# Causal mask of the decay matrix: four GpSimd selects per head replaced by a third matmul into the same PSUM bank

**Profile.** The page is one execution under the profiler, slowest core; times in us unless marked ns, Lnnn a source line. Parts: engine busy times, 40 slices in busy tenths (PEclk is TensorE's granted clock), DMA queues, the critical chain, the costliest instruction groups (busy, mean ns, idle before and its releaser), DMA issues.

```text
span 2119.5 us, 40259 instructions
## 1 busy us (share of the span) xinstructions
PE 1965.7 (93%) x13890; PEld 1601.6 (76%) x13890; DVE 1196.7 (56%) x2128; ACT 929.4 (44%) x2955; POOL 826.8 (39%) x1212
## 2 busy tenths in 40 slices
PE   5799999999999999999999999999998699999999
PEld 3687878787888878787878787888878575757474
DVE  5656565665666656656565665665665434443433
ACT  2455454546364545455454646364544421212121
POOL 1254554646363636455454646363635100000000
PEclk8899999999999999999999999999999899999999
DMA  2011111111010101011111111010104411213010
GB/s 96 16 36 26 32 37 22 32 27 36 19 40 20 40 15 40 20 35 27 28 37 22 33 26 40 15 41 18 40 15 146 135 45 54 76 38 92 30 50 20
DMA packets 220094, 85.40 MB, mean 40 GB/s; under 512 B 138321, under 2 KB 204241, under 8 KB 219281
## 3 DMA queue, kind: packets, MB, share of 16 engines
q1 hardware_dynamic: 220048, 84.83, 15.7%
HBM read 57.28 MB, written 27.53 MB: 40 GB/s over the span
## 4 chain that ended last, share of the span: by engine, by line
PE 61%; issue 16%; DVE 16%; ACT 3%; POOL 2%; DMA 1%; DVEq 0%; ACTq 0%; POOLq 0%; SPq 0%
PE bank L550 26%; PE bank L856 4%; DVE kT L1400 3%; PE bank L803 3%; PE bank L668 3%; PE bank L820 3%; PE bank L797 2%; DVE t L1474 2%; PE bank L819 2%; PE bank L813 2%; DVE tT L1472 2%; DVE tT L1463 2%; PE bank L760 2%; PE bank L771 2%; POOL pT L1727 2%
## 5 line engine op out<-in xcount | busy, mean ns | idle before, releaser
L550 PE MATMUL bank<-x_hi,w_hi 128*128 128x512 f32 x1024 | 426.1, 416 | 22.3 <-DVE w_lo L1347 12.0
L550 PE MATMUL bank<-x_lo,w_hi 128*128 128x512 f32 x1024 | 405.4, 396 | 0.0
L550 PE MATMUL bank<-x_hi,w_lo 128*128 128x512 f32 x1024 | 405.2, 396 | 0.0
L550 PEld LDWEIGHTS bank<-x_hi,w_hi 128*128 128x128 f32 x1024 | 193.4, 189 | 73.3 <-issue 16.4
L550 PEld LDWEIGHTS bank<-x_hi,w_lo 128*128 128x128 f32 x1024 | 193.2, 189 | 40.1
L550 PEld LDWEIGHTS bank<-x_lo,w_hi 128*128 128x128 f32 x1024 | 193.9, 189 | 31.5
L1400 DVE SCALAR_TENSOR_TENSOR qT<-bank,cw,qT 128x511 f32<-128x511 f32 (+2 forms) x192 | 143.4, 747 | 83.6 <-ACT qT L1039 79.0
L1400 DVE SCALAR_TENSOR_TENSOR vT<-bank,cw,vT 128x511 f32<-128x511 f32 (+2 forms) x192 | 143.2, 746 | 51.5 <-ACT vT L1039 47.0
L1834 POOL TENSOR_TENSOR rstd<-ve,mhalf 128x1 f32<-128x1 f32 x32 | 17.4, 543 | 389.9 <-DVE ve L1577 389.9
L1198 ACT ACTIVATE o_tmp<-bank 128x128 f32<-128x128 f32 x256 | 67.4, 278 | 218.4 <-PE bank L820 218.4
L1802 POOL TENSOR_TENSOR o_rstd<-o_ms,minus_half 128x4 f32<-128x4 f32 x64 | 70.5, 1101 | 220.4 <-DVE o_ms L1495 220.4
(11 more groups left out here) (223 smaller groups left out, 4717.4 us busy)
## 6 DMA issues: line engine op xcount, KB each, us to landing
w_raw<-in_w_heads SPq DMA_DIRECT2D x64, 256.0 KB, 2.8
o_d<-og SPq DMA_DIRECT2D x64, 256.0 KB, 2.6
o_raw<-o_d SPq DMA_DIRECT2D x16, 1024.0 KB, 6.1
x_in<-in_x SPq DMA_DIRECT2D x16, 256.0 KB, 3.0
blkN_d<-nT SPq DMA_DIRECT2D x64, 64.0 KB, 2.0
t<-blkT_d SPq DMA_DIRECT2D x64, 64.0 KB, 2.4
wo_raw<-in_w_out SPq DMA_DIRECT2D x4, 1024.0 KB, 8.2
x_res<-in_x SPq DMA_DIRECT2D x16, 256.0 KB, 2.8
```

The costliest lines, as they stand in the source:

```text
L550: last = mm(bank[bk][:, :], w[:, kind % 2, d, :], xx[:, d, b * S:(b + 1) * S], start=(n == 0), stop=(n == 3 * ND - 1))
```

**Starting point.**

| | before |
|---|---|
| median of 3 runs | 2117.27 us (2116.85 to 2121.35) |
| the profiled execution | 2121.35 us, span 2119.5 us |
| TensorE busy (matmul) | 1965.7 us, 93% of the span |
| VectorE busy | 1196.7 us, 56% |
| ScalarE busy | 929.4 us, 44% |
| GpSimd busy | 826.8 us, 39% |
| mean granted TensorE clock | 0.984 |
| chain that ended last | PE 61%, issue 16%, DVE 16%, ACT 3%, POOL 2% |

**Reference program.**

```python
qkv = silu(causal_conv(layernorm(x) @ Wqkv));  q, k = l2norm(q), l2norm(k)
g = -exp(A_log) * softplus(x @ Wa + dt_bias);  beta = sigmoid(x @ Wb)
def step(M, inp):                      # scan over 512 tokens
    q_t, k_t, v_t, b_t, g_t = inp
    M = M * exp(g_t)
    Mk = einsum('bhd,bhdv->bhv', k_t, M)
    M = M + einsum('bhd,bhv->bhdv', k_t, (v_t - Mk) * b_t)
    return M, einsum('bhd,bhdv->bhv', q_t, M)
```

**Change tried.** The sum of the decays gets a third matmul, identity times a tile that holds -30000 where i > t and 0 elsewhere, broadcast over the four batches; exp then gives zero there. The four selects on `pT` and the wait for them are gone. Two more constant tiles are made at the start.

```diff
+MASKED = -30000.0
     ident = sb("ident", [P, P])
+    ident_r = sb("ident_r", [P, P], F32R)
     tri = sb("tri", [P, P])
     after_r = sb("after_r", [P, P], F32R)
     ones_r = sb("ones_r", [P, P], F32R)
+    neg_r = sb("neg_r", [P, P], F32R)
...
-    masked = sem("masked")
...
                     mm(bank[3][:, :], after_r[:, :], hi, start=True, stop=False)
-                    mm(bank[3][:, :], after_r[:, :], lo, start=False, stop=True).then_inc(decay_mm, 1)
+                    mm(bank[3][:, :], after_r[:, :], lo, start=False, stop=False)
+                    mm(bank[3][:, :], ident_r[:, :], neg_r[:, :].unsqueeze(1).to_broadcast([P, B, P]),
+                       start=False, stop=True).then_inc(decay_mm, 1)
...
                         dve.wait_ge(nT_done, 4 * h + 4)
-                    dve.wait_ge(masked, 4 * h + c + 1)
                     tt(pT[:, :, c, :], grid(5 + 2 * (c % 2)), pT[:, :, c, :], ALU.mult).then_inc(pT_done, 1)
...
             triangle(ident[:, :], ALU.not_equal, 1.0, 0.0, 1, -1)
+            chain(nc.gpsimd.tensor_copy(ident_r[:, :], ident[:, :]))
...
             chain(nc.gpsimd.tensor_copy(after_r[:, :], mask[:, :]))
+            triangle(mask[:, :], ALU.is_ge, MASKED, 0.0, -1, 1)
+            chain(nc.gpsimd.tensor_copy(neg_r[:, :], mask[:, :]))
...
-                pool.wait_ge(nT_done, 4 * h + 4)
-                hold(pool, "pool")
-                for c in range(NC):
-                    nc.gpsimd.affine_select(out=pT[:, :, c, :], in_=pT[:, :, c, :], compare_op=ALU.is_ge, fill=0.0, base=0,
-                                            pattern=[[0, B], [1, P]], channel_multiplier=-1).then_inc(masked, 1)
                 pool.wait_ge(gam_done, 4 * h + 4)
```

**Estimate beforehand.** TensorE was taken to bound the kernel nearly everywhere, VectorE in short stretches including each head's first 18 us. Selects give back 0; matmuls add 0.4 us x 16 heads, about 6.4 us: 2123.5 us, range 2117 to 2131.

**Effect.** Change in run time: +0.64%.

| | before | changed kernel |
|---|---|---|
| median of 7 runs | 2118.13 us (2116.85 to 2122.89) | 2130.90 us (2129.05 to 2138.05) |
| ratio | 1 | 1.0064, 95% interval 1.0047 to 1.0082 |
| span of the profiled execution | 2119.5 us | 2132.9 us |
| TensorE busy | 1965.7 us | 1988.0 us |
| GpSimd busy | 826.8 us | 790.2 us |

The change costs 12.8 us, about twice the 6.4 us of the prediction's sum.

A forecast was written before the change was run, and what follows sets the result against it.

The forecast's parts named there:

- the prediction's sum: Whole kernel: added matmuls delay the chain to VectorE by 0.4 us a head, times 16, about 6.4 us.
- Removing the selects gives nothing: GpSimd's four selects on `pT`: 2.40 us with 3.6 us of slack, so their 64 executions give back 0.
- Half of the added matmuls hide in waits, and the other half delays each head by 0.4 us: Start of each head: chunks 2 and 3 disappear in TensorE's waits; the delay taken is 0.4 us of 0.92 us work.
- chunk 1's exp and GpSimd's next product: First stage of a head: both start when TensorE releases them, behind two new matmuls, 0.46 us later; `gt` is the product.

**Why the prediction missed by half, and what the change really cost.**

**Removing the selects gives nothing: right.** The prediction held that the four selects on GpSimd end 3.6 us before VectorE reads their result. With the selects taken out and nothing added the kernel took 2120.07 us against 2119.71 us, ratio 0.9997 (0.9988 to 1.0007).

**Half of the added matmuls hide in waits, and the other half delays each head by 0.4 us: right, with 0.46 us measured.** With the third matmul in chunks 2 and 3 alone the kernel was at 0.999 (0.9981 to 1.0) of the time before, and the head stayed at 98.9 us. With it in all four chunks the shortest heads took 99.4 us: 0.46 us more, two spacings of 0.23 us, for chunks 0 and 1. TensorE's waits for `k_tok` shrank by 3.7 and 3.4 us and swallowed the rest of the 14.7 us of added work. The prediction named chunk 1's exp and GpSimd's next product as the operations that the added matmuls hold up, and the trace agrees: the exp waited 1.37 us instead of 0.93 for TensorE, the product 0.68 us instead of 0.24. Which share is chunk 0's and which chunk 1's was not run apart.

**The step that failed: 16 heads times the steady delay is the whole cost.** The sum of 16 x 0.4 = 6.4 us had no term for TensorE's clock. Measured are 12.8 us, in two parts. The larger one is the steady delay, 16 x 0.46 = 7.4 us, a little above the 0.4 us a head of the sum. The other, some 5.4 us, was put at nothing: TensorE's granted clock falls to 0.50 of full speed (1.2 GHz) at the end of a head, behind an idle gap of 2.66 us, and it does so more often in the changed kernel. The gap is there with and without the change, but in the profiled executions the clock fell at 2 of the 15 boundaries between heads before and at 8 with the change. That both parts are needed shows in executions of equal mean granted clock (0.983): there the two kernels are 7.2 us apart (median spans of 2120.6 and 2127.8 us), the steady delay alone, and not 12.8 us. The profiled execution of the changed kernel was one of its slower ones; in it the falls account for 9.5 us over those heads (11.2 us against 1.7 us) beside 6.9 us of steady delay. The measured 2130.9 us lies just inside the range of 2117 to 2131 us, but that does not confirm the sum, which had nothing for the falls.

What shows that the added falls come with the longer head, and not with the mask or the third matmul, is a kernel without any of the change and with two other 512-column matmuls per head: its shortest heads took 99.4 us, the clock fell at 8 boundaries, and it took 1.0059 (1.0041 to 1.0077) of the time before, like the changed kernel with 1.0064 (1.0047 to 1.0082). In the profiled executions the three kernels with heads of 98.9 us (before, selects removed, third matmul in chunks 2 and 3) had 2 falls each; the three with heads of 99.4 us (changed, third matmul beside the selects, two other matmuls) had 8 each. All executions bear it out by their mean granted clock: 0.983 to 0.987 in 46 executions of kernels with the short head, 0.978 to 0.983 in 16 of kernels with the long one.

The sign was there to be read: the trace of before has two boundaries at half clock, and one of them is in a head of 100.22 us among heads of 98.9 us. In the table of its 40 slices they don't show.

**Spread between executions.** The eight executions of the changed kernel order by clock: spans of 2127.3, 2127.8 and 2128.5 us at a mean of 0.983, 2129.2 at 0.982, 2131.4 at 0.981, 2132.9 at 0.980, 2135.3 at 0.979, 2136.3 at 0.978. The Trainium skill, in "TensorE: Matmul & The Clock Gate", section "What's actually happening", says that the monitor which sets the clock runs free of the kernel, so that one kernel meets it in a different phase each time. That agrees with this spread, and with falls that come at two or three consecutive heads and then pause (near 186 and 288, then 686, 785 and 889, then 1288, 1388 and 1490 us in the changed kernel).

**What stays open.** That the idle gap triggers the falls is argued and not proven. With the gap filled by eleven matmuls, in the kernel before and in the changed one, the clock fell at none of the 15 boundaries without another wait. But at the other 15 TensorE waited 3.0 to 3.5 us for its own code (25.7 us in 8 waits in the kernel before), the clock fell at 9 of these, and both kernels became slower (ratios 1.0138 and 1.0205). Why heads of 98.9 us meet so few falls was not shown either: with one idle gap per head, only two head lengths were run, and a third could meet more or fewer.

**What to carry to other kernels.**

An operation added to the bounding engine costs what is left after the waits near it: two of four matmuls were free here, because they stood where TensorE waited for VectorE anyway, and the other two cost their full spacing. A loop with a recurring idle gap on TensorE can turn a small change of its length into more or fewer falls of the clock, so count the stretches at half clock, head by head, before and after, and split the difference into the steady part (shortest iterations) and the falls. Compare such kernels by several executions, since the falls differ between them, and look at those of equal mean granted clock: what is left there is the steady part.

**What was not expected of the hardware.**

- An idle gap of 2.66 us once in 99 us stood ahead of the falls to 1.2 GHz, at 8 of 15 boundaries of the changed kernel, and a fall cost 1.4 us on average (11.2 us over 8).
- Two small VectorE operations on 128x4 elements ahead of `k_tok` (those that write `k_sqe` and `cvec`) take 0.16 to 0.17 us when GpSimd is idle. While GpSimd ran a product of 1.05 us they took 0.21 to 0.81 us, and all 62 such operations of the changed kernel ended 0.02 to 0.03 us after that product. The reciprocal between them kept its 0.18 us. One case, in which the product ends at 1097.03 + 1.05 = 1098.08 and the operation at 1098.11:
```profile
1097.03 1.05 POOL L1721 TENSOR_TENSOR gt<-tri,ghi_h 128x512 fp32r<-128x512 f32 x1 [0.68 <-PE bank L620]
...
1097.30 0.81 DVE L1430 TENSOR_SCALAR k_sqe<-k_sq 128x4 f32<-128x4 f32 x1 [0.15 <-ACT vv L1076]
...
1098.13 0.18 DVE L1432 RECIPROCAL k_inv<-k_sqe 128x4 f32<-128x4 f32 x1
```
- Eleven more matmuls in TensorE's loop body made the kernel before 29.5 us slower (2149.22 us against 2119.71 us), of which its trace shows 25.7 us as waits for code; with four more, in the changed kernel, the instruction queue carried 26 packets against 25, and no such wait came.
